# Four experts with early row blocks, h in units of four tiles, and shorter last groups

**Profile.** How to read it: one execution, slowest core, us unless ns; L and a number is a source line. 1 busy time by engine, 2 the same in 40 slices (tenths; PEclk the granted TensorE clock), 3 DMA queues, 4 the chain that set the end, 5 groups by cost and what they waited for, 6 DMA issues and landing times.

```text
span 1384.9 us, 19130 instructions
## 1 busy us (share of the span) xinstructions
PE 1340.0 (97%) x6150; PEld 1083.4 (78%) x6150; DVE 1206.5 (87%) x2181; ACT 1017.9 (73%) x1261; POOL 246.7 (18%) x198
## 2 busy tenths in 40 slices
PE   7999999999999999999999999999999998889995
PEld 5778888788888888888888888888888786677883
DVE  5779999999999999999999999999999998645562
ACT  4668788787887877878878788788787885655662
POOL 0000101101011011010110101101101011355766
PEclk9999999999999999999999999999999999999998
DMA  8999999999999999999999999999999997384541
GB/s 287 289 312 392 371 367 404 362 393 379 365 404 366 385 391 365 397 370 370 400 364 380 381 369 393 362 377 391 365 387 371 358 402 265 105 248 134 174 133 35
DMA packets 177298, 462.65 MB, mean 334 GB/s; under 512 B 27254, under 2 KB 70410, under 8 KB 177197
## 3 DMA queue, kind: packets, MB, share of 16 engines
q1 hardware_dynamic: 163372, 449.54, 88.3%
q0 software_dynamic: 13824, 11.88, 2.9%
HBM read 434.46 MB, written 31.75 MB: 337 GB/s over the span
## 4 chain that ended last, share of the span: by engine, by line
PE 66%; DVE 20%; DMA 5%; issue 4%; ACT 2%; SPq 1%; POOL 1%; POOLq 0%; ACTq 0%; DVEq 0%
PE acc L996 18%; PE acc L997 17%; PE acc L998 17%; DVE a_lo L640 15%; DMA raw<-adj_main 3%; PE downs L1100 2%; PE items L980 2%; ACT a_hi L427 2%; POOL out L1190 1%; PE turned L1025 1%; PE acc L1011 1%; DVE xn L667 1%; DVE pay L694 1%; PE users L1063 1%; PE items L976 1%
## 5 line engine op out<-in xcount | busy, mean ns | idle before, releaser
L427 ACT ACTIVATE a_hi<-raw 128x1000 fp32r<-128x1000 f32 x780 | 797.4, 1038 | 209.2 <-PE acc L998 111.9
L640 DVE TENSOR_TENSOR a_lo<-raw,a_hi 128x1000 fp32r<-128x1000 f32 x780 | 897.5, 1193 | 50.6 <-ACT a_hi L427 45.8
L996 PE MATMUL acc<-a_hi,h_hi 128*128 128x500 f32 x1560 | 628.4, 403 | 6.7 <-DVE a_lo L640 6.1
L997 PE MATMUL acc<-a_lo,h_hi 128*128 128x500 f32 x1560 | 611.0, 392 | 0.0
L998 PE MATMUL acc<-a_hi,h_lo 128*128 128x500 f32 x1560 | 606.2, 389 | 0.0
L996 PEld LDWEIGHTS acc<-a_hi,h_hi 128*128 128x128 f32 x1560 | 294.7, 189 | 86.4 <-DVE a_lo L640 24.8
L998 PEld LDWEIGHTS acc<-a_hi,h_lo 128*128 128x128 f32 x1560 | 294.3, 189 | 60.4
L997 PEld LDWEIGHTS acc<-a_lo,h_hi 128*128 128x128 f32 x1560 | 293.9, 188 | 56.7 <-issue 4.4
L1172 POOL DMA_INDIRECT slots<-pay,slot_i x80 | 132.2, 1653 | 972.3 <-DVE slot_i L766 898.8
L1190 POOL DMA_INDIRECT out<-nat x112 | 113.2, 1011 | 63.8 <-DVE nat L892 34.8
L530 ACT ACTIVATE yt<-downs,wgt 128x448 f32<-128x448 f32 (+1 forms) x32 | 18.8, 587 | 60.2 <-issue 34.9
(11 more groups left out here) (131 smaller groups left out, 910.7 us busy)
## 6 DMA issues: line engine op xcount, KB each, us to landing
raw<-adj_main SPq DMA_DIRECT2D x780, 500.0 KB, 7.1
nat<-slots SPq DMA_DIRECT2D x15, 451.5 KB, 5.0
nat<-slots SPq DMA_DIRECT2D x26, 225.8 KB, 3.3
y_all<-yt SPq DMA_DIRECT2D x24, 224.0 KB, 4.1
xt<-x_t SPq DMA_DIRECT2D x20, 250.0 KB, 6.8
early<-item_t SPq DMA_DIRECT2D x39, 128.0 KB, 3.3
xin<-x_in SPq DMA_DIRECT2D x20, 224.0 KB
out<-pay SPq DMA_DIRECT2D x20, 224.0 KB
```

Of the source, the lines that this page charges most:

```text
L427: nc.scalar.activation(a_hi[n % SPLIT][:], raw[n % RAW][:], ACT.Copy).then_inc(hi_ready, 1)
L640: nc.vector.tensor_tensor(a_lo[n % SPLIT][:], raw[n % RAW][:], a_hi[n % SPLIT][:].bitcast(f32), ALU.subtract).then_inc(lo_ready, 1)
L996: nc.tensor.matmul(acc[par], wh, hi, start=(t == 0), stop=False)
L997: nc.tensor.matmul(acc[par], wh, lo, start=False, stop=False)
```

**Timings so far.**

| what | value |
|---|---|
| median of three runs | 1387.38 us (1384.26 to 1389.86) |
| the profiled execution: time, span | 1386.83 us, 1384.9 us |
| TensorE busy | 1340.0 us (97%) |
| VectorE, ScalarE busy | 1206.5 us (87%), 1017.9 us (73%) |
| GpSimd busy | 246.7 us (18%) |
| DMA | 462.65 MB, mean 334 GB/s |

**Computes.**

```python
x = x + relu(adj @ (item_feat @ W_item.T + b_item) + layernorm(x) @ W_user.T + b_user)   # adj 10000 x 10000, 128 features
t = layernorm(x)
probs = softmax(t @ gate_w + gate_b)             # 8 experts
idx = argmax(probs); pos = place of the token among those of its expert; kept = pos < 1563
buf[idx, pos] = t                                 # tokens over the capacity are dropped
ybuf = relu(buf @ w1[e] + b1[e]) @ w2[e] + b2[e]  # 128 -> 512 -> 128 for each expert e
x = x + nan_to_num(ybuf[idx, pos] * probs[idx] * kept)
```

**Change tried.**

- Four experts instead of three do their first two groups (six blocks) early. Each expert has its own buffer of weights (four instead of three); the rings of x and of the hidden layer are one shorter.
- h is made in units of four tiles (512 columns of a PSUM bank) instead of two, with one bias matmul each; 21 matmuls with the bias instead of 40.
- In the last block the weights are issued at chunks 4, 22 and 30 (three experts) and after it (the fourth), each with an older chunk to wait for. Their splits move into the stream for ScalarE, and for the first expert on VectorE too. The first group of rows is turned at chunk 37. Routing of the block before is done some chunks sooner.
- `down` follows `up` by one group instead of two, and from group 8 on the output is turned back and combined two groups behind `up` instead of three.
- The last expert takes its groups as 4, 4, 2, 2, 2 blocks instead of 4, 2, 4, 4.

```diff
+SOON = 4
+WR = 4
+HR = 2
+XR = 3
+SEQ = ([x for e in range(SOON) for x in units(e, (0, 1))] + [x for e in range(SOON) for x in units(e, (2, 3))]
+       + [x for e in range(SOON, E - 1) for x in units(e, range(G))]
+       + units(E - 1, (0, 2)) + [(E - 1, 3, GFIRST[3] + b, PAIR) for b in range(0, GROUPS[3], PAIR)] + units(E - 1, (1,)))
...
+            return [s - 3] if s < NEAR else [s - 3, s - 2] if s == NEAR else [s - 2]
...
-        W_PAST, NAT_PAST = 27, [15, 29]
+        RAW_PAST = [0, 10, 20, 30]
+        SPLIT_PAST = [6, 16, 26, 36]
+        NAT_PAST = 25
...
-                    if c == 30 and u == NB - 1:
-                        load_xt(u)
-                        for e in range(SOON):
-                            load_w(e)
+                    if u == NB - 1:
+                        if c == 30:
+                            load_xt(u)
+                        for e in range(SOON - 1):
+                            if c == (4, 22, 30)[e]:
+                                load_w(e)
...
                 elif e >= 1:
-                    sp.wait_ge(chunk_done, ALL - CHUNKS + W_PAST)
+                    sp.wait_ge(chunk_done, ALL - CHUNKS + RAW_PAST[e])
...
+                    if u == NB - 1 and c == 37:
+                        turn_x(0)
...
-            for s in range(9, S):
-                up(s)
-                if s + LEAD < S:
-                    turn_x(s + LEAD)
-                down(s - DOWN_LAG)
-                if s <= S - 3:
-                    turn_y(s - FINISH_LAG)
-                if s >= S - 3:
-                    turn_y(s - DOWN_LAG)
-            for s in range(S - DOWN_LAG, S):
-                down(s)
-                turn_y(s)
+            for s in range(3, S):
+                up(s)
+                for t in finished(s):
+                    turn_y(t)
+                down(s - 1)
+                if s + 2 < S:
+                    turn_x(s + 2)
+            down(S - 1)
+            turn_y(S - 2)
+            turn_y(S - 1)
```

More of the change, by code:

```diff
@@ L32, with unit_tiles, unit_of @@
 PARTS = 3
-AHEAD = 2
+HT = 4
+IT = 3
+UNITS = 1 + (KT - CT) // HT
+def unit_tiles(k):
+    return (0, CT) if k == 0 else (CT + (k - 1) * HT, HT) if k < UNITS else (KT, 1)
+def unit_of(c):
+    return (c + 1) // 2 if c < FULL else UNITS
 ROWS = 112
@@ L44, with units @@
 TOUCHED = 4
[L45 to L48, removed]
+SOON = 4
+SOON_GROUPS = 2
+def units(e, groups):
+    return [(e, g, GFIRST[g], GROUPS[g]) for g in groups]
+SEQ = ([x for e in range(SOON) for x in units(e, (0, 1))] + [x for e in range(SOON) for x in units(e, (2, 3))]
+       + [x for e in range(SOON, E - 1) for x in units(e, range(G))]
+       + units(E - 1, (0, 2)) + [(E - 1, 3, GFIRST[3] + b, PAIR) for b in range(0, GROUPS[3], PAIR)] + units(E - 1, (1,)))
 S = len(SEQ)
-LEAD = 2
+FIRST = [min(s for s in range(S) if SEQ[s][0] == e) for e in range(E)]
+LAST = [max(s for s in range(S) if SEQ[s][0] == e) for e in range(E)]
 NS = 2
-DOWN_LAG = 2
-FINISH_LAG = 3
+NEAR = 2 * SOON
+HR = 2
+XR = 3
+WR = 4
+NATA = GFIRST[SOON_GROUPS]
 YT = 4
-WR = 3
-HR = 3
-XR = 4
 PROB, TOKEN, XN, W = 128, 129, 130, 258
@@ L106, in program @@
         w2r_0 = sb("w2r0", [P, FC, D])
-        early = sb("early", [P, max(4 * CT * P, max(GROUPS) * W)])
-        itm = [early[:, i * CT * P:(i + 1) * CT * P] for i in range(4)]
+        early = sb("early", [P, max(IT * HT * P, max(GROUPS) * W)])
+        itm = [early[:, i * HT * P:(i + 1) * HT * P] for i in range(IT)]
         fill = early[0:ROWS, 0:max(GROUPS) * W].rearrange("p (k w) -> p k w", w=W)
@@ L174, in sb @@
                 return serving.enter_context(nc.sbuf_tensor(name, shape, dt))
[L176 to L184, removed]
+            w1r, w2r, w1h, w1l, w2h, w2l = [w1r_0], [w2r_0], [], [], [], []
+            for i in range(WR):
+                if i >= 1:
+                    w1r.append(sb(f"w1r{i}", [P, F]))
+                    w2r.append(sb(f"w2r{i}", [P, FC, D]))
+                w1h.append(sb(f"w1h{i}", [P, F], f32r))
+                w1l.append(sb(f"w1l{i}", [P, F], f32r))
+                w2h.append(sb(f"w2h{i}", [P, NS, D], f32r))
+                w2l.append(sb(f"w2l{i}", [P, NS, D], f32r))
+            yt = [sb(f"yt{i}", [P, GC]) for i in range(2)]
+            nat_a = [sb(f"nat_a{i}", [ROWS, NATA, W]) for i in range(NATS)]
+            xh, xl = [], []
+            for i in range(XR):
+                xh.append(sb(f"xh{i}", [P, GC], f32r))
+                xl.append(sb(f"xl{i}", [P, GC], f32r))
+            nat_b = [sb(f"nat_b{i}", [ROWS, BLOCKS - NATA, W]) for i in range(NATS)]
             hr = [sb(f"hr{i}", [P, FC, GC]) for i in range(HR)]
@@ L187, in program @@
             hl = [sb(f"hl{i}", [P, NS, GC], f32r) for i in range(HR)]
-            yt = [sb(f"yt{i}", [P, GC]) for i in range(YT)]
+            yt += [sb(f"yt{i}", [P, GC]) for i in range(2, YT)]
             ysum = sb("ysum", [P, S])
@@ L205, in program @@
         ps_x1 = users[:, 0:U]
-        ps_h = [t[:, 0:CT * D] for t in items]
+        ps_h = [t[:, 0:HT * D] for t in items]
         ps_1 = [t[:, 0:GC] for t in (items[0], items[1], acc[0], acc[1])]
@@ L215, in program @@
         rest_full = sem("rest_full")
-        itm_full = [sem(f"itm_full{i}") for i in range(4)]
+        itm_full = [sem(f"itm_full{i}") for i in range(IT)]
         x_full = [sem(f"x_full{i}") for i in range(2)]
@@ L276, in _, with load_item @@
             sp.dma_start(wgt[:], weights).then_inc(consts_in, 16)
[L278 to L281, removed]
+            def load_item(k):
+                at, n = unit_tiles(k)
+                if k >= IT:
+                    sp.wait_ge(h_made, k - IT + 1)
+                sp.dma_start(itm[k % IT][:, 0:n * P], item_t[:, at * P:(at + n) * P]).then_inc(itm_full[k % IT], 16)
             def body(u, par):
@@ L289, in body @@
                 for c in range(FULL):
-                    if first:
-                        load_item(c)
+                    if first and c == 0:
+                        load_item(0)
+                        load_item(1)
+                    elif first and c % 2 == 1 and unit_of(c) + 1 < UNITS:
+                        load_item(unit_of(c) + 1)
                     n = order(u, c)
@@ L381, in _ @@
             store_y(0)
+            store_y(1)
             wait_alone(sp, tail_ready, 1)
@@ L384, in _ @@
                 fill_tail(e, tails_soon)
-            store_y(1)
+            store_y(2)
+            for e in range(SOON, E):
+                fill_tail(e, tails_set)
             sp.wait_ge(pages_ready, 1)
@@ L392, in _, with h_high @@
                 load_pairs(e, (2, 3))
[L393 to L396, removed]
+                if e >= 1:
+                    store_y(2 + e)
             sp.wait_ge(tails_set, 16 * (E - SOON))
[L398 to L406, removed]
+            for s in range(SOON + 2, S):
+                store_y(s)
+                for e in range(SOON, E):
+                    if s == FIRST[e] - 6:
+                        load_w(e)
+                    if s == FIRST[e] - 5:
                         load_rows(e)
[L408 to L411, removed]
             for i in range(YT):
-                sp.wait_ge(y_stored[i], 16 * S // YT)
+                sp.wait_ge(y_stored[i], 16 * len(range(i, S, YT)))
         @block.scalar
         def _(act):
[L417 to L420, removed]
+            def h_high(k):
+                act.wait_ge(h_made, k + 1)
+                at, n = unit_tiles(k)
+                rows = P if k < UNITS else RS
+                nc.scalar.activation(h_hi[0:rows, at * D:(at + n) * D], ps_h[k % 2][0:rows, 0:n * D], ACT.Copy).then_inc(hhi_ready, 1)
             def split_high(u, c):
@@ L472, in body @@
                     split_high(u, c)
-                    if first:
-                        h_high(c + 1)
+                    if first and unit_of(c + 1) > unit_of(c):
+                        h_high(unit_of(c + 1))
                     if c == 3 and not first:
                         relu(u - 1, 1 - par)
+                    if u == NB - 1:
+                        for e in range(SOON - 1):
+                            if c == 33 + 2 * e:
+                                w_high(e)
                     if c == (17 if u < NB - 1 else 15):
@@ L484, in body @@
                         copy_x1(u - 1, 1 - par)
-                    if c == (26 if u < NB - 1 else 21) and not first:
+                    if c == (26 if u < NB - 1 else 20) and not first:
                         exp_(u - 1)
                 round_rest(u)
[L489 to L492, removed]
             def w_high(e):
@@ L498, in w_high @@
                 if e >= WR:
-                    act.wait_ge(down_made, AT[e - WR, G - 1] + 1)
+                    act.wait_ge(down_made, LAST[e - WR] + 1)
                 else:
-                    act.wait_ge(chunk_done, ALL - CHUNKS + W_PAST)
+                    act.wait_ge(chunk_done, ALL - CHUNKS + SPLIT_PAST[e])
                 nc.scalar.activation(w1h[i][:], w1r[i][:], ACT.Copy)
```

(176 more changed lines are left out.)

96 lines of the change are left out of this document (36 added, 60 removed).

**Forecast.** TensorE on the adjacency product was taken to bound most of the span, unchanged; the terms -6 - 4 + 3 - 5 - 1 + 1 = -12 us from 1387.4 gave 1375 us, between 1365 and 1383.

**Effect.** Run time went down by 1.5%.

The changed kernel takes 1366.14 us (median of 4 runs, 1365.08 to 1368.43) against 1387.64 us; the ratio is 0.9849 with a 95% interval of 0.9825 to 0.9874. The two profiled executions have spans of 1384.9 and 1365.0 us, 19.9 us apart.

A forecast was written before the change was run, and what follows sets the result against it.

The forecast's parts named there:

- the second round: Early experts' remaining groups: a fourth early expert mostly removes 2.83 us idle and the lower clock at 1210, about 4 us back.
- the first block: Start of the stream: half as many bias matmuls in the first block give perhaps 1 us.
- the smaller groups: Cost of working in smaller groups: about 1 us lost.
- the end of the stream: Seam between adjacency product and experts: spread weight loads and three experts' splits moved into the stream, about 6 us back.
- the tail: After the last down matmul: earlier returns and last groups of two leave four writes less, 5.0 us gained.
- The gap at 1250 us: Idle of 1.98 us, expected to stay and grow perhaps 3 us: expert 4's rows wait behind 32 blocks, not 26.
- the strongest way to a slower kernel: Expert 4's rows come late, TensorE stalls some 14 us and again for the next expert: 1390 us; slower 0.04.
- the other half of that step: At the seam: three experts' splits move into the stream, within the about 6 us back shared with spread weight loads.

**Why the prediction was right, and where it was not.**

The forecast was 1375 us, 12 us faster, with a range of 1365 to 1383. The kernel came out at 1366.1 us, 21.5 us faster. The direction and the range held, though the time lies only 1.1 us above the lower end. The sum was too small by 9 us, and it would have been further off without luck: the term of the second round was 10 us too small, those of the first block and of the smaller groups nearly 3 us, and about 5 us too much at the end of the stream and in the tail made up for a part of it.

**The main cause.** The fourth early expert gives TensorE six more row blocks to work on while the tokens of the last block are gated, counted and scattered, before the remaining rows of the early experts (the second round) can be loaded. With three early experts and everything else of the change left in, the kernel took 1376.3 us instead of 1366.1, its ratio to before was 0.9933 instead of 0.9849, and TensorE waited 13.7 us instead of 4.2 for the second round's rows, which landed at the same moment (1209.4 and 1209.7 us). The fourth expert is worth 10 us of the 21.5 by the times and nearly 12 us by the ratios.

**The second round, forecast at 4 us gained and 3 lost: the step that failed.** From the end of the stream to the end of the 16th down group (56 row blocks, four experts) the kernel took 96.1 us instead of 107.3, a gain of 11.2 us. Three traces with the old expert part range from 104.9 to 107.3 us, so 9 to 11 us are shown. Two errors are in the step.

- The gain was sized by the idle seen at one spot (2.8 us and a lower clock at 1210 us). That idle wasn't the cost. With one landing as the gate, which TensorE has to wait for, six more blocks ahead of it are worth their own time of work, as long as TensorE still comes to the gate before it opens. In the steady experts 14 blocks take 21.2 us in both kernels, so six are 9.1 us; between three and four early experts 9.6 were measured. In all, TensorE's waits in this stretch fell from 11.5 us (2.9 and 1.6 us for the low parts of x, 2.0 us at the gate, 2.3 us for a weight split, and smaller ones) to 5.0 us.
- The gap at 1250 us was put down to the rows of expert 4 (the fifth, counted from 0), queued behind GpSimd's writes, and expected to stay and grow. It was something else. In the trace of before, TensorE waits there for the split of the fourth expert's weights. They had no buffer of their own and were issued only at 1240.3 us, and ScalarE began the split at 1249.9 us:

```profile
1240.31 0.37 SPq L342 DMA_DIRECT2D w1r<-w_in  x1
...
1249.94 0.62 ACT L502 ACTIVATE w1h<-w1r 128x512 fp32r<-128x512 f32 x1
...
1251.98 0.47 PE L1079 MATMUL items<-xh,w1h 128*128 128x448 f32 x1 [2.31 <-DVE w2l L867]
1252.29 0.36 PE L1080 MATMUL items<-xl,w1h 128*128 128x448 f32 x1
1252.49 0.37 PE L1081 MATMUL items<-xh,w1l 128*128 128x448 f32 x1
...
1254.26 0.57 PE L1079 MATMUL acc<-xh,w1h 128*128 128x448 f32 x1
1254.63 0.57 PE L1080 MATMUL acc<-xl,w1h 128*128 128x448 f32 x1
```

With four buffers and the load just behind the stream the wait is gone; from 1218 to 1270 us TensorE never idles after the change. The growth by 3 us never came: the rows of expert 4 were there in time, though their writes came behind 32 blocks. A stall of 14 us for these rows had also been named as the strongest way to a slower kernel, and nothing of it was seen.

**The end of the stream, forecast at 6 us gained.** SyncE waited 6.2 us for chunk 27 before it could load weights, and issued no adjacency meanwhile. The reading was right that this starves the stream, and the DMA share of 0.60 went up to 1.03. But the idle of two windows was counted as if all of it came from that wait. The last block took 61.5 us instead of 64.0, a gain of 2.5 us. With the three experts' weights issued at one point again, SyncE waited 5.8 us and the block took 62.8 us, so a wait of about 6 us costs TensorE only 1.3. A last block without the wait is still 5.4 us longer than the 56.1 us of the others. With the same 1.57 MB of weights loaded in another block, that block and the next grew by 1.3 to 2.7 us together; the rest is open. Moving the splits and the first turning of rows into the stream, the other half of that step, is worth 1.1 us by the trace and nothing that the timing shows.

**The tail, forecast at 5 us gained.** Smaller last groups were to leave GpSimd four writes less behind VectorE's last result. The mechanism was right and the size off: 3.4 us. With the last expert's old groups put back, the time from the last down matmul to the end is 15.7 us, with the new ones 12.3 us. It was two writes less (2.5 us), as GpSimd is still behind by four writes of earlier groups. The last result itself comes 0.9 us sooner after the last down matmul.

**Half as many bias matmuls in the first block, forecast at 1 us gained.** The first block ended 3.5 us earlier, more than forecast. By block 18 the lead was 2.1 us, and with the new units of h alone in the kernel before the time didn't change (1386.8 against 1386.7 us, ratio 0.9996 with an interval of 0.9975 to 1.0017). As a contribution to the total, 1 us fits what can be measured. Why part of the lead goes was not isolated. The trace only shows that after the change the first two blocks behind block 0 take 57.2 and 57.1 us where before they took 56.6 and 56.1, at a DMA share of 0.99 and 1.00.

**The smaller groups, forecast to cost 1 us.** From the 16th down group to the last down matmul the kernel gained 0.7 us. In the last expert by itself, the groups of two cost 0.4 us of TensorE's time (19.3 against 18.9 us with the old groups and the rest of the change kept).

**What to carry to other kernels.**

Where one landing gates a stage, a wait of two or four microseconds in front of it says little of what more independent work is worth: the bound is the work itself. So ask when the gate opens and how much work is done by then, rather than how long the last wait is. With three early experts, the new order brought TensorE to the gate 22.7 us behind the end of the stream instead of 31.6, and with less work done (`down` had finished 12 row blocks instead of 16). It all turned into a wait of 13.7 us, and the stretch took 105.7 us, no shorter than the 104.9 to 107.3 us of the old order. Look also at what is ready and stands behind the gate in program order: in the changed kernel one `up` and two `down` groups of early rows stand there while TensorE waits 4.2 us. Putting them ahead was not run. A gap should be named by the operand that its first instruction waited for, before a plausible neighbour is charged with it.

**What the runs showed of the hardware.**

The low clock reaches beyond the gap that it follows. In the rows at 1252 us above, TensorE had waited 2.31 us, ran matmuls of 448 columns 0.20 us apart for more than 1 us, and then, while it was at work, 0.37 us apart. Behind a long wait it is at the low level from the start: with three early experts the clock fell within the wait of 13.7 us (the second line below: 0.63 us of work in 10 us, clock 0.50). When work resumed, matmuls of 224 columns ran 0.21 us apart for some 3 us, against 0.11 us ahead of the wait.

```profile
1190.00:1200.00 10.00, 5.64 (x30) 4.39 (x28) 5.96 (x19) 3.81 (x9) 6.82 (x7) 0.88 0.74 200
1200.00:1210.00 10.00, 0.63 (x4) 0.63 (x5) 0.00 (x0) 0.00 (x0) 3.65 (x4) 0.50 0.85 241
```

So a wait costs more than its length. The Trainium skill, page "TensorE: Matmul & The Clock Gate", section "What's actually happening", says that the clock knows only two levels, 1.2 and 2.4 GHz. The trace agrees: a granted 0.83 or 0.88 of a 10 us window mixes the two, and in the long gap of the kernel with three early experts a whole window stood at 0.50.

1.57 MB put into a stream at a DMA share of 1.00 to 1.01 cost 1.3 to 2.7 us, less than the 4.2 us that their size and 375 GB/s would give. The stream had some room, though its share of busy time shows none: from 607 to 664 us, around block 10, the rate went from 381 to 392 GB/s and the share from 1.01 to 1.04.

The end of the kernel is 3.3 us behind the last write that GpSimd issued (1360.78 + 0.94 = 1361.7, end at 1365.0). The Trainium skill, page "DMA: Bandwidth & Descriptors", section "Anatomy of one DMA — SWDGE (gpsimd) path", gives about 2.0 us as the fixed cost of one DMA, whatever its size. The measurement here is longer, and also holds the closing waits and the end of the program; the run doesn't separate them.
